# Eight places for gathered rows, 39 tiles and bodies of eight tiles in the feed-forward loops of a six-stage kernel

## What was changed

The gathered rows get eight places, the results keep four (their place in `work` moves up). The first kind has 39 tiles, which is as many as eight experts can need: T x 2 / 256 full ones and one part-filled for each expert but one. Its bodies have eight tiles in place of four, so the last body has seven; the counts of earlier transfers on each semaphore are kept for each place.

```diff
-TILES = (-(-(2 * T + E * (TS - 1)) // (TS * 4)) * 4, E * CAPACITY // TS)
+TILES = (2 * T // TS + E - 1, E * CAPACITY // TS)
 SLOTS = max(TILES) * TS
-BODY = (4, 8)
+BODY = (8, 8)
 SHARE = (1, CAPACITY // TS)
 W_SLOTS = (4, 2)
-X_RING = 4
+X_RING = 8
+Y_RING = 4
...
-            self.ring0 = sum(TILES[q] // X_RING for q in before)
...
+            self.x0 = earlier((X_RING, X_RING), TILES)
+            self.y0 = earlier((Y_RING, Y_RING), TILES)
+            self.w0 = earlier(W_SLOTS, [n // share for n, share in zip(TILES, SHARE)])
+            self.bodies = -(-self.tiles // self.body)
...
+def places_of(s, i, last):
+
+    return s.tiles - i * s.body if last else s.body
...
-        ys = work[:, 4096:4096 + X_RING * 2 * D].rearrange("p (s h d) -> p s h d", s=X_RING, h=2)
+        ys = work[:, 5120:5120 + Y_RING * 2 * D].rearrange("p (s h d) -> p s h d", s=Y_RING, h=2)
...
-                for q in range(s.body):
+                for q in range(places_of(s, i, last)):
...
-            bodies(engine_loop(act), s.tiles // s.body, body)
+            bodies(engine_loop(act), s.bodies, body)
...
-                        in_=ys[:, t % X_RING, h, :], in_offset=None).then_inc(y_out[t % X_RING], 16)
+                        in_=ys[:, t % Y_RING, h, :], in_offset=None).then_inc(y_out[t % Y_RING], 16)
...
-                        if not first or q >= X_RING:
-
-                            dve.wait_ge(y_out[r], 32 * (s.ring0 + i * (s.body // X_RING) + q // X_RING))
+                        if not first or q >= Y_RING:
+
+                            dve.wait_ge(y_out[r], 32 * (s.y0[r] + i * (s.body // Y_RING) + q // Y_RING))
```

More of the change, by code:

```diff
@@ L171, in __init__, with earlier @@
             before = [int(q[3]) for q in stages[:k] if q.startswith("ffn")]
-            self.ring0 = sum(TILES[q] // X_RING for q in before)
-            self.w0 = [sum(TILES[q] // SHARE[q] // W_SLOTS[q] for q in before if w < W_SLOTS[q])
-                       for w in range(max(W_SLOTS))]
+            def earlier(ring, counts):
+                return [sum(len(range(r, counts[q], ring[q])) for q in before if r < ring[q]) for r in range(max(ring))]
+            self.x0 = earlier((X_RING, X_RING), TILES)
+            self.y0 = earlier((Y_RING, Y_RING), TILES)
+            self.w0 = earlier(W_SLOTS, [n // share for n, share in zip(TILES, SHARE)])
+            self.bodies = -(-self.tiles // self.body)
         else:
@@ L350, in build @@
         xs_in = [sem(f"xs_in{r}") for r in range(X_RING)]
-        y_out = [sem(f"y_out{r}") for r in range(X_RING)]
+        y_out = [sem(f"y_out{r}") for r in range(Y_RING)]
         gathered = [sem(f"gathered{j}") for j in range(NB)]
@@ L459, in body @@
             def body(i, first, last):
-                if last:
-                    return
-                for q in range(s.share - 1, s.body, s.share):
+                for q in range(s.share - 1, places_of(s, i, last), s.share):
                     n, w = i * (s.body // s.share) + q // s.share, (q // s.share) % s.w_slots
+                    if last and n + s.w_slots >= s.tiles // s.share:
+                        return
                     sp.wait_ge(s.y_ready, i * s.body + q + 1)
                     weights(n + s.w_slots, w)
-            bodies(engine_loop(sp), s.tiles // s.body, body)
-            for r in range(X_RING):
-                sp.wait_ge(y_out[r], 32 * (s.ring0 + s.tiles // X_RING))
+            bodies(engine_loop(sp), s.bodies, body)
+            for r in range(Y_RING):
+                sp.wait_ge(y_out[r], 32 * (s.y0[r] + len(range(r, s.tiles, Y_RING))))
             for j in range(NB):
@@ L560, in body @@
                     last_.then_inc(s.gelu_done, 1)
-                    if not last or q + 1 < s.body:
+                    if not last or i * s.body + q + 1 < s.tiles:
                         evacuate(t + 1, q + 1)
             evacuate(0, 0)
-            bodies(engine_loop(act), s.tiles // s.body, body)
+            bodies(engine_loop(act), s.bodies, body)
             if zero:
@@ L694, in turn @@
                 t, r = i * s.body + q, q % X_RING
-                pe.wait_ge(xs_in[r], 32 * (s.ring0 + 1 + i * (s.body // X_RING) + q // X_RING))
+                pe.wait_ge(xs_in[r], 32 * (s.x0[r] + 1 + i * (s.body // X_RING) + q // X_RING))
                 if not first or q >= 2:
@@ L731, in body @@
             def body(i, first, last):
-                for q in range(s.body):
+                size = places_of(s, i, last)
+                for q in range(size):
                     up(i, q, first)
-                    if q + 1 < s.body:
+                    if q + 1 < size:
                         turn(i, q + 1, first)
@@ L743, in body @@
                 if last:
-                    down(i, s.body - 1, False)
+                    down(i, size - 1, False)
             turn(0, 0, True)
-            bodies(engine_loop(pe), s.tiles // s.body, body)
+            bodies(engine_loop(pe), s.bodies, body)
         def pe_attention(pe, s):
@@ L1225, in body @@
                 def body(i, first, last):
-                    for q in range(s.body):
-                        t, r = i * s.body + q, q % X_RING
+                    for q in range(places_of(s, i, last)):
+                        t, r = i * s.body + q, q % Y_RING
                         dve.wait_ge(s.down_done, t + 1)
-                        if not first or q >= X_RING:
-                            dve.wait_ge(y_out[r], 32 * (s.ring0 + i * (s.body // X_RING) + q // X_RING))
+                        if not first or q >= Y_RING:
+                            dve.wait_ge(y_out[r], 32 * (s.y0[r] + i * (s.body // Y_RING) + q // Y_RING))
                         src = ps[:, 6 + q % 2, 0:2 * D].rearrange("p (h d) -> p h d", h=2)
@@ L1239, in body @@
                         ins_.then_inc(s.y_ready, 1)
-                bodies(engine_loop(dve), s.tiles // s.body, body)
+                bodies(engine_loop(dve), s.bodies, body)
                 for j in range(NB):
```

## The program it belongs to

```python
x = x + 0.5 * _L0_ffn_ref(_layernorm(x), ...)   # ffn0: every token of an expert is computed
x = x + _L0_attn_ref(_layernorm(x), ...)        # attention, 16 heads of 8
x = x + 0.5 * _L0_ffn_ref(_layernorm(x), ...)   # ffn0
x = x + 0.5 * _L1_ffn_ref(_layernorm(x), ...)   # ffn1: at most 1024 rows an expert, the rest dropped
x = x + _L1_attn_ref(_layernorm(x), ...)        # causal attention
x = x + 0.5 * _L1_ffn_ref(_layernorm(x), ...)   # ffn1

# ffn0, for each expert e, with cw its weight for each token (0 for most)
y = gelu(flat @ w1[e].T + b1[e])
y = y @ w2[e].T + b2[e]
out = out + y * cw[:, None]
# ffn1, on rows sorted by expert
h = gelu(einsum('ech,ehf->ecf', xb, w1)); y = einsum('ecf,efh->ech', h, w2)
```

## Where the time went without the edit

| | before |
|---|---|
| measured time, median of 3 (lowest to highest) | 2640.47 us (2640.15 to 2642.09) |
| the profiled execution's own time | 2643.21 us |
| its span | 2641.4 us |
| TensorE matmul (PE) busy | 2078.5 us, 79% |
| VectorE (DVE) busy | 1601.7 us, 61% |
| ScalarE (ACT) busy | 1365.0 us, 52% |
| GpSimd (POOL) busy | 732.7 us, 28% |
| share of the chain that ended last: PE, DVE, POOL | 55%, 16%, 16% |
| of it the stores L954, the gathers L945 | 8%, 7% |

### Its profile

How to read it: one execution, slowest core, us unless ns; L and a number is a source line. 1 busy time by engine, 2 the same in 40 slices (tenths; PEclk the granted TensorE clock), 3 DMA queues, 4 the chain that set the end, 5 groups by cost and what they waited for, 6 DMA issues and landing times.

```text
span 2641.4 us, 78739 instructions
## 1 busy us (share of the span) xinstructions
PE 2078.5 (79%) x32776; PEld 1438.0 (54%) x32776; DVE 1601.7 (61%) x2912; ACT 1365.0 (52%) x3028; POOL 732.7 (28%) x884
## 2 busy tenths in 40 slices
PE   1688347999999999974876148738999999993883
PEld 0577323555555555542765047714777777772773
DVE  6300498888888888866001950066777777758003
ACT  1433243777777777763432322233666666663221
POOL 0477421000000000001776137711111111100773
PEclk9799777999999999996998569965999999996997
DMA  3355512111111111102555313233111111101224
GB/s 100 120 168 169 126 48 74 33 32 32 31 33 33 33 33 31 32 6 80 184 165 146 82 28 83 68 85 98 44 45 44 45 45 45 45 24 48 74 76 121
DMA packets 146568, 185.61 MB, mean 70 GB/s; under 512 B 38433, under 2 KB 104897, under 8 KB 146113
## 3 DMA queue, kind: packets, MB, share of 16 engines
q1 hardware_dynamic: 127808, 143.14, 18.2%
q0 software_dynamic: 18432, 37.79, 5.4%
HBM read 133.66 MB, written 41.94 MB: 66 GB/s over the span
## 4 chain that ended last, share of the span: by engine, by line
PE 55%; DVE 16%; POOL 16%; issue 7%; DMA 4%; SPq 1%; ACT 1%; POOLq 0%; DVEq 0%; ACTq 0%
PE ps L807 32%; PE ps L885 14%; POOL results L954 8%; POOL work L945 7%; PE ps L714 2%; PE ps L726 2%; DMA work<-tokens_in,token_of 2%; DVE sums L1062 1%; DVE xnT L1185 1%; DVE x L1251 1%; PE ps L828 1%; DVE xn L1262 1%; DVE rowmax L1336 1%; DVE work L1181 1%; DVE xn L1257 1%
## 5 line engine op out<-in xcount | busy, mean ns | idle before, releaser
L620 ACT ACTIVATE work<-ps 128x512 f32<-128x512 f32 (+3 forms) x1792 | 909.3, 553 | 366.2 <-PE ps L807 354.6
L1336 DVE TENSOR_REDUCE rowmax<-ps 128x1 f32<-128x1024 f32 (+7 forms) x1024 | 978.7, 987 | 185.7 <-PE ps L807 173.6
L807 PE MATMUL ps<-qs,ks 128*32 128x512 bf16 (+3 forms) x7168 | 642.5, 358 | 0.1
L807 PE MATMUL ps<-ks,qs 96*32 96x512 bf16 (+3 forms) x7168 | 601.7, 365 | 11.5 <-DVE rowmax L1336 6.2
L885 PE MATMUL ps<-work,vr 128*32 128x256 f32 (+1 forms) x7424 | 601.3, 351 | 1.6 <-ACT osb L608 1.4
L945 POOL DMA_INDIRECT work<-tokens_in,token_of x288 | 279.3, 970 | 416.9 <-DVE token_of L1205 330.4
L1000 POOL TENSOR_TENSOR mp<-mf,nil 8x128 bf16<-8x128 f32 x128 | 57.2, 447 | 1153.8 <-DVE mf L1344 1153.8
L807 PEld LDWEIGHTS ps<-qs,ks 128*32 128x32 bf16 x7168 | 256.6, 96 | 122.1 <-ACT work L620 4.8
L807 PE MATMUL ps<-cbf 128*32 128x128 bf16 x4096 | 320.7, 221 | 0.0
L885 PEld LDWEIGHTS ps<-work,vr 128*32 128x32 f32 x7424 | 253.3, 109 | 113.5 <-issue 11.5
L954 POOL DMA_INDIRECT results<-work,row_of x288 | 281.2, 976 | 94.8 <-issue 84.1
(11 more groups left out here) (173 smaller groups left out, 1612.3 us busy)
## 6 DMA issues: line engine op xcount, KB each, us to landing
wts<-in_experts SPq DMA_DIRECT2D x80, 578.0 KB
qs<-q_parts SPq DMA_DIRECT2D x128, 144.0 KB
ks<-k_parts SPq DMA_DIRECT2D x384, 48.0 KB
work<-results SPq DMA_DIRECT2D x64, 256.0 KB, 5.1
tokens_in<-xn SPq DMA_DIRECT2D x8, 1024.0 KB, 5.1
wts<-in_experts SPq DMA_DIRECT2D x16, 512.0 KB
q_parts<-parts SPq DMA_DIRECT2D x48, 128.0 KB, 2.4
k_parts<-parts SPq DMA_DIRECT2D x48, 128.0 KB, 2.4
```

Source lines behind the costliest of these rows:

```text
L620: nc.scalar.activation(ws[:, kt, hf * BLK + lo:(hf + 1) * BLK], ps[:, g % 3, lo:BLK], ACT.Exp, scale=s.scale).then_inc(s.exp_done, 1)
L807: mm = nc.tensor.matmul(ps[own, bank, c0:c1], weights[:, own], moving, start=start, stop=stop, skip_group_check=True)
L1336: return v.tensor_reduce(rowmax[:, (r + 2) % RING, q:q + 1], wide, AX.X, ALU.max)
```

## Forecast, written ahead of the run

The prediction took GpSimd, issuing every gather and store, to bound the feed-forward loops. One tile and the first wait saved in two stages, 2 x (5.1 + 3.6) = 17.4 us, gave 2640.5 to 2623 us, range 2615 to 2632.

## Measured

The kernel now needs 0.76% less time.

The changed kernel takes 2621.06 us, the median of four runs (2620.23 to 2622.15), against 2641.15 us before (2640.15 to 2642.09, four runs): a ratio of 0.9924 with a 95% interval of 0.9907 to 0.9941, 20.1 us less. The forecast was 2623 us, within 2615 to 2632.

What follows compares the result with a forecast made beforehand.

Steps and rivals of the forecast that it cites:

- the tiles: Feed-forward loops of the first kind: one tile fewer in each of two stages, 5.1 us each on GpSimd.
- the first wait: Loops of the first kind: GpSimd's 3.88 us wait before its first store goes, 3.6 us beyond the usual gap.
- The second kind of loop gains nothing: Feed-forward loops of the second kind: 32 tiles stay and there was no such wait before the first store, so no gain.
- Bodies of eight tiles gain nothing: Loops of the first kind: longer bodies change only engines that wait for GpSimd; no time counted for them.
- TensorE is far enough ahead at the end: Loop ends: TensorE three or four tiles ahead, finishing the remaining five in about 20 us against 25 us of stores.
- the rival reading: Feed-forward loops: the places pay because TensorE no longer waits for rows; no size or chance given.

## Looking back

### Why the prediction was right

The forecast was 2623 us and the changed kernel took 2621.06, 20.1 us less than before. The main cause is that in the feed-forward loops GpSimd, which issues all indirect gathers and stores, sets the time, and that it now issues eight transfers fewer and no longer waits before its first store: the four loops together, from its first gather to its last store, took 738.08 us before and 719.06 after in the profiled executions, 19.0 us. The other 1.1 us are not accounted for; stretches that the change doesn't touch differ by more than that from one execution to another (below). The 19.0 us split into three: the tiles, the first wait and a cheaper order of issues. The forecast had the first two, 10.2 and 7.2 us, and put the third at nothing.

**A tile costs 5.1 us, and two went. Right.** The forecast took GpSimd's price for a tile: two gathers and two stores at 1.28 us each, 5.12 us. With 36 tiles in place of 39 the two loops of the first kind were 15.32 and 15.37 us shorter, 5.11 and 5.12 us a tile; with 40, 5.27 and 5.21 longer. TensorE's own 4.0 us a tile would have given 12.0 for the three. This part is 10.2 us. The profiled length of an issue is not the transfer's: in the kernel before GpSimd's row for a gather lasts 0.94 to 1.11 us, while its data landed 2.5 us after issue (median). The Trainium skill, page "Perfetto Trace Analysis", section "DMA Instruction — SWDGE (GPSIMD)", says that such a row ends when the descriptors have been written, not when the data has moved; the trace agrees in so far as the data landed 2.5 us after issue against rows of about 0.96; what GpSimd does within a row no run here shows. The same page, section "What "DMA-bound" means", names this kind of limit: the issuing engine's sequencer track is solid with DMA slices, which stand for the making of descriptors. GpSimd's track in the loops comes near to that, with slices of 0.94 to 0.99 us and 0.30 us between them.

**The wait before the first store goes. Right, with a size that varies.** The forecast took 3.6 us off each loop of the first kind. With four places GpSimd issued 12 gathers, of half a tile each, and then waited for the first result; the wait was 3.88 and 3.74 us in the two loops of the first kind, 3.58 and 3.44 beyond the usual gap, 7.0 us in all. The store after the second of these waits:

```profile
1255.23 0.99 POOL L954 DMA_INDIRECT results<-work,row_of  x1 [3.74 <-DVE work L1236]
```

With eight places it issues 20 gathers first and doesn't wait. Putting four places back into the changed kernel brought the wait back, 3.98 and 5.26 us, along with 1.11 and 1.99 us in which a gather waited for a place, and the kernel took 2639.21 us against 2644.25 for the kernel before on that chip: 4.5 us less by the ratio, where the two tiles alone should have given 10.2. The forecast treated 3.6 us as fixed. It is what TensorE takes for its first tiles less what GpSimd has to do meanwhile, and TensorE's part varied from loop to loop. The windows of the first loop, each row a stretch with its length, the busy time of TensorE's matmuls, its weight loads, VectorE, ScalarE and GpSimd, TensorE's granted clock (0.50 is 1.2 GHz, 1.00 is 2.4 GHz), DMA share and GB/s; first the kernel before:

```profile
90.00:97.00 7.00, 0.12 (x1) 0.15 (x2) 0.00 (x0) 0.00 (x0) 5.34 (x6) 0.50 0.87 311
97.00:104.00 7.00, 4.84 (x14) 3.44 (x15) 0.00 (x0) 3.48 (x7) 5.30 (x6) 0.70 0.22 56
104.00:111.00 7.00, 7.00 (x49) 6.41 (x49) 0.42 (x1) 3.39 (x10) 2.51 (x4) 1.00 0.21 52
```

and the changed kernel:

```profile
90.00:97.00 7.00, 0.00 (x0) 0.00 (x0) 0.00 (x0) 0.00 (x0) 5.19 (x6) 0.50 0.87 303
97.00:104.00 7.00, 4.87 (x12) 3.23 (x12) 0.00 (x0) 3.21 (x7) 5.46 (x6) 0.50 0.21 58
104.00:111.00 7.00, 6.68 (x25) 5.86 (x26) 0.00 (x0) 2.10 (x7) 5.17 (x7) 0.54 0.19 47
```

TensorE comes into the loop at the lower level after a stretch with hardly any work, and the rise came later in the changed kernel; its first result came at 111.35 us instead of 107.53. With four places that would have been a longer wait; with eight, GpSimd had gathers to issue until 114.2 and the delay cost nothing. So beside the longer bodies the places are worth nearly twice the forecast's 7.2 us: at 40 tiles with bodies of eight in both, eight places instead of four took the loops from 743.36 to 729.73 us, 13.6 us, and the kernel from 2645.42 to 2632.23 us, since with four places its waits were longer than those of the kernel before. Against the loops of the kernel before (738.08 us) they gained 8.35 us.

**The second kind of loop gains nothing. Nearly right.** The forecast expected nothing where the number of tiles, 32, stays and no first wait was seen. These two loops gained 0.41 and 0.50 us. The forecast left out that issues are cheaper in company of their own kind: a gather starts every 1.25 us and a store every 1.26 us where several tiles' worth follow each other, and every 1.28 us where they alternate. Eight places put 8 more gathers in a row at the start and 8 more stores in a row at the end of each loop: 8 x 0.03 + 8 x 0.02 = 0.4 us a loop by these rows. After the tile and the wait are taken off, the four loops have 0.45, 0.40, 0.41 and 0.50 us left, 1.8 us together against 1.6 by these rows: 10.2 + 7.0 + 1.8 = 19.0 us, where the 1.8 is what was left.

**Bodies of eight tiles gain nothing. Right; that they cost nothing is not shown.** The forecast said that they change only engines that wait for GpSimd. With 40 tiles and four places the kernel had the longer bodies alone and took 2645.42 us against 2644.25 (ratio 1.0004, 0.9995 to 1.0014). But in the kernel before the first result of a loop of the first kind came 18.0 and 17.8 us after the first gather, and in the ten such loops of the five kernels with bodies of eight it came after 18.3 to 22.0 us. In the kernel with the longer bodies alone it came after 20.4 us in both, and its profiled loops were 2.4 and 2.7 us longer than before, because GpSimd waited. Whether the bodies delay the first result is open. With eight places it does not matter here: the first store is issued 25.0 to 25.2 us after the first gather in any case.

**TensorE is far enough ahead at the end. Right, by 2.2 us.** The forecast put TensorE three or four tiles ahead when the last gather has been issued, with five left that take about 20 us against 25 us of stores. In the first loop of the changed kernel the stores of ten tiles were left then; three results were ready, seven were not, and the last of them came 20.9 us later, 2.2 us before its store. So the time was right and the number of tiles was not. What holds TensorE back there are the result places. Waits of TensorE for gathered rows over the whole span, in the kernel before and then in the changed one (L701 and L712 are the transposes):

```profile
PE ps L701 <- DMA work<-tokens_in,token_of: 131.7, 71, 9.7
```

```profile
PE ps L712 <- DMA work<-tokens_in,token_of: 33.1, 4, 10.6
```

and those of VectorE for a free result place in the changed kernel (results of the first and of the second kind), for which the profile shows no wait before:

```profile
DVE work L1248 <- DMA results<-work,row_of: 225.0, 49, 6.3
DVE work L1250 <- DMA results<-work,row_of: 225.0, 53, 6.5
```

TensorE waits some 99 us less for rows, and VectorE 450 us more for places, in a change worth 20 us. Of TensorE's waits 73 us only have another name now (L725 the up products, L737 the down products):

```profile
PE ps L725 <- issue: 38.5, 27, 2.1
PE ps L737 <- DVE work L1250: 34.9, 32, 2.0
```

38.5 us have no releaser in the profile, and 34.9 are for VectorE, which waits for a place. TensorE runs ahead until the four result places are full and then goes at GpSimd's pace. That the places pay by ending these waits was the rival reading, and it falls with the loops of the second kind: TensorE's waits for rows went from 54.7 to 12.1 us there, and the loops became only 0.41 and 0.50 us shorter. With 36 tiles, too, a tile was worth GpSimd's 5.12 us and not TensorE's 4.0. The chain that ended last gives GpSimd 10% in place of 16% and TensorE 61% in place of 55%, and here it misleads, probably because with all places full every engine is released by another, so that the chain can go through any of them. What decides is that GpSimd has no idle time beyond 0.3 us between issues.

**The two profiles differ by more than the change.** The two profiled executions differ by 23.0 us, more than the medians' 20.1. The loops hold 19.0. The stretch from the last store of the third loop to the first gather of the fourth, which is the end of the third stage, the causal attention and the routing after it, took 725.22 us before and 719.63 after, and the change touches nothing there. The part before its main loop, kernel before and then changed kernel:

```profile
1772.00:1837.00 65.00, 56.46 (x216) 25.14 (x218) 44.02 (x50) 26.09 (x45) 17.64 (x17) 0.62 0.41 117
```

```profile
1754.00:1814.00 60.00, 50.38 (x216) 23.80 (x217) 42.90 (x49) 25.62 (x45) 18.13 (x17) 0.69 0.45 126
```

As many TensorE instructions (216) took 56.46 us of its time at a granted clock of 0.62 and 50.38 at 0.69. In all six traces the whole stretch took 719.6, 720.1, 724.8, 725.2, 725.8 and 726.8 us, in no order of tiles. The two short ones are kernels with eight places (39 and 40 tiles), but the third kernel with eight places (36 tiles) took 725.8. Two single profiles, one beside the other, would have put those 5.6 us down to the change.

### What to carry to other kernels

Where one engine issues every indirect transfer, count its issues and its idle time between them before anything else: where there was none in this kernel, other engines' waits, however long, were worth nothing, and the gains were fewer issues and no wait at the start of the loop. Places for gathered rows were worth the wait that they bridge at the start, and beyond it some 0.4 us a loop from issues of one kind in a row; numbers of places other than four and eight were not tried. Padding of a tile count for the sake of even loop bodies costs whole tiles of the limiting engine, here 5.1 us each.

### What was not expected of the hardware

TensorE's first result in the first loop differed by 3.8 us between the two traces (107.53 and 111.35). In the loops of the first kind the up products of the first tile took 3.4 to 3.8 us in all six kernels, against 1.9 to 2.0 once the clock had risen, and in some of these loops those of the second tile took 3.4 to 3.8 us too. With eight places the longer run of gathers on GpSimd hides this: no store waited. Why the clock rose later in some loops than in others stays open. The second tile was late in six of the ten loops with bodies of eight, and in neither of the two before; but it differed between loops of one kernel too (with 40 tiles and eight places the second tile's up products took 1.99 us in the first loop and 3.43 in the second), so the change is not shown to be its cause.
